# Expert weights of a mixture stage copied from table rows on chip instead of from copies in DRAM

## The chip, the cores and the metric

The kernel runs on one core of one Trainium2 chip. The metric is the time on the device of one execution, in microseconds (us), as the median of several runs. TensorE is called PE here, VectorE DVE, ScalarE ACT, GpSimd POOL; SP is the sync engine, whose queue issues most DMA transfers.

## The reference

Four layers with residual sums act on x of 16 x 256 tokens with 128 features: a state-space-like mixing layer, a mixture of 9 experts (two for each token), attention with 16 heads, and a mixture of 64 experts, eight for each token, with a shared expert. The change lies in the last one:

```python
aff = xf @ centroids.T                        # [tokens, 64]
_, idx = top_k(aff + expert_biases, 8)
w = sigmoid(take_along_axis(aff, idx)); w = w / (sum(w) + 1e-8)
cw = zeros((tokens, 64)).at[arange(tokens)[:, None], idx].add(w)
h = silu(einsum('td,edf->etf', xf, W_up))     # F = 64 for each expert
y = einsum('etf,efd->etd', h, W_down)
out = shared(xf) + einsum('etd,te->td', y, cw)
```

All 64 experts are computed for all tokens, and the weight of a token that didn't choose an expert is zero.

## The kernel before, in words

The last stage goes through eight tiles of 512 tokens. Tiles 0 and 1 and the last two are written out, the others run in a loop of two. A tile has 33 units: unit 0 is the shared expert, units 1 to 32 each hold a pair of experts, 2 x 64 features on 128 partitions. The tokens lie along the free axis.

For each unit PE multiplies three times into a PSUM bank (`e_up`, L2478 to L2480: the operands are split into a high and a low part), ACT takes the silu (`e_silu`, L1227), DVE multiplies with the weights of the two experts (`e_h`, L2004), ACT rounds the product to its high part (`e_hi`, L1238), DVE or POOL makes the low part (L2011, L927), and PE multiplies three times into the tile's output bank (`e_down`, L2496 to L2498), four units behind `e_up`.

The weights come as a table with one row for an expert and one column for a token, but `e_h` needs each row on 64 partitions. Before, this is done in two ways. In units 1 to 8 PE spreads the rows by a matmul with a 0/1 matrix (`selr` times `cwT`, L2483), into a bank of its own. For units 9 to 32, ACT copies the table to `cwS` (L1111); SP's queue writes it eight times to DRAM (`spread_rows`, L624; each copy is read for eight of the 64 partitions), waits until these have landed, and loads it in four pieces of six units (`load_rows`, L616) into three buffers of `cwB`. One load fills 128 partitions with 12 KB each. A buffer is loaded again when its last product is done, which SP waits for (L616, L642).

The table of tile t + 1 is made during tile t: layer norm and transposing (L1769, L2259), logits (L2267), then a list of small DVE steps, each put behind one unit by `STEP_AT`, and the table is turned by PE behind unit `X4_SPREAD` = 30 (L2273), copied by ACT to `cwT` and `cwS` (L1110, L1111), and taken over by SP. SP's queue works in this order: result of the tile before (L649), piece 4 of this tile, copies of the next tile's table, its pieces 1 to 3. Every engine works through its own list in order; the positions of the routing steps in it are numbers written by hand.

Of the kernel before, what the change touches and what calls it, by code (L numbers as in the profile page):

```python
# [54 lines left out]
def bass_two_layers(nc, x, W1, b1, W2, b2, W3, b3, Wr, Wg, Wu, Wd, WkT, WqT, WvT, WuT, kln_w, kln_b, qln_w, qln_b,  # L55
# [32 lines left out]
    with ExitStack() as ctx:  # L88
# [144 lines left out]
        def sb2(name, shape, dt):  # L233
# [64 lines left out]
        cwT = sb("cwT", [P, 2, TT], F32R)  # L298
# [7 lines left out]
        cwS = sb("cwS", [HB, TT], F32)  # L306
# [23 lines left out]
            "blk_xT", "blk_xh", "blk_xl", "blk_gu", "blk_silu", "blk_h", "blk_hT", "blk_hh", "blk_hl", "blk_y", "blk_yb"))  # L330
# [13 lines left out]
        u_up, u_cw, u_sg, u_h, u_hh, u_hl, u_dn, u_oT, u_y, u_T = (sem(n) for n in (  # L344
            "e_up", "e_weight", "e_silu", "e_h", "e_hh", "e_hl", "e_down", "e_outT", "e_y", "e_out_T"))
# [22 lines left out]
        DVE_S, DVE_D, DVE_D1 = 4, 19, 20  # L368
# [81 lines left out]
        BANKS_USED = [(use, u, bank_(u)) for u in range(NP2 + 1) for use, bank_, there in (  # L450
            ("up", up_bank, True), ("spread", spread_bank, 0 < u <= NS)) if there]

        def wait_bank(eng, t, use, u):

            n = BANKS_USED.index((use, u, up_bank(u) if use == "up" else spread_bank(u)))
            earlier = [(a, v, t) for a, v, k in BANKS_USED[:n] if k == BANKS_USED[n][2]]
            if not earlier:
                if isinstance(t, int) and t == 0:
                    return
                earlier = [(a, v, t - 1) for a, v, k in BANKS_USED if k == BANKS_USED[n][2]]  # L460
            a, v, t_of = earlier[-1]
            if v == 0:
                eng.wait_ge(u_sg0, t_of + 1)
            elif a == "spread" or broadcast_unit(v):
                eng.wait_ge(u_h, t_of * NP2 + v)
            else:
                eng.wait_ge(u_sg, t_of * NP2 + v)
# [5 lines left out]
        X4_TURN, X4_LOGITS, X4_SILU, X4_SPREAD = 11, 14, 17, 30  # L473
# [50 lines left out]
        def _(sp_):  # L524
# [2061 lines left out]
```

## Time and profile before

| | us |
|---|---|
| median of 3 runs | 1030.16 (1029.76 to 1031.01) |
| the profiled execution | 1027.82 |
| its span, first to last instruction | 1026.0 |
| PE busy in the span | 945.5 (92%) |
| DVE busy | 822.3 (80%) |
| ACT busy | 701.2 (68%) |
| POOL busy | 479.6 (47%) |

Busy time of PE counts overlapping matmuls once; their ends are modelled, so the distance between two starts says more than the length of one. The clock column is the TensorE clock that was granted, as a share of the full one. A wait is shown at the engine that stood still, with the one that ended it. For DMA, the share is the mean busy share of the core's 16 DMA engines; a share a little over 1 comes from packets that are put down to the slice in which they end. Time to landing runs from the issue on the queue to the last byte, so it holds what stood ahead in the queue.

### The profile page before, as it was taken

The numbers are of one execution on the slowest core, as the hardware profiler recorded it, in microseconds if no ns is written. First come the engines' busy times: TensorE is split into PE (matmuls) and PEld (weight loads), VectorE is DVE, ScalarE is ACT, GpSimd is POOL, SyncE is SP. The second block draws the span as 40 slices with busy tenths as digits, with TensorE's granted clock in tenths as the row PEclk, the third lists the DMA queues.
The fourth block names the chain that finished last, engine by engine and source line by source line (L and its number), as shares of the span: only waits on it lengthen the run. The fifth ranks groups of instructions, "written<-read, shape, count | busy, mean of one in ns | idle before, by whom it ended". The sixth has DMA issues, their size and how long they took to land.

```text
span 1026.0 us, 20126 instructions
## 1 busy us (share of the span) xinstructions
PE 945.5 (92%) x6082; PEld 752.8 (73%) x6115; DVE 822.3 (80%) x1938; ACT 701.2 (68%) x1394; POOL 479.6 (47%) x550
## 2 busy tenths in 40 slices
PE   3685999999789999999999979999999999999997
PEld 2564998999657777677777657777777777777786
DVE  6888777778778888888887668888788888887865
ACT  3763554555368777877777667777677778787775
POOL 3278771106556565655644304444444444443443
PEclk9666999999889999999999999999999999999999
DMA  8994332222201100110100019292929292939392
GB/s 254 400 388 166 111 93 67 73 61 67 61 21 32 32 22 22 32 32 22 27 27 12 1 32 214 65 230 58 232 57 221 68 215 71 209 77 213 76 213 55
DMA packets 69156, 110.99 MB, mean 108 GB/s; under 512 B 16784, under 2 KB 54707, under 8 KB 64963
## 3 DMA queue, kind: packets, MB, share of 16 engines
q1 hardware_dynamic: 64080, 100.72, 37.3%
q0 software_dynamic: 4384, 8.99, 3.0%
q8 instruction: 49, 0.80, 0.3%
q14 instruction: 49, 0.39, 0.1%
q10 hardware_dynamic: 594, 0.09, 0.0%
HBM read 70.90 MB, written 38.86 MB: 107 GB/s over the span
## 4 chain that ended last, share of the span: by engine, by line
PE 70%; DVE 16%; ACT 5%; DMA 4%; issue 3%; SPq 2%; DVEq 0%; POOLq 0%; ACTq 0%
PE ps L2496 5%; PE ps L2478 5%; PE ps L2480 5%; PE ps L2479 4%; PE ps L2498 4%; PE ps L2497 4%; PE ps L2199 3%; PE ps L2309 3%; PE ps L2331 3%; DVE nm L1919 3%; PE ps L2303 3%; DMA cwB<-cwd 3%; PE ps L2348 3%; PE ps L2177 2%; PE ps L2179 2%
## 5 line engine op out<-in xcount | busy, mean ns | idle before, releaser
L927 POOL TENSOR_TENSOR hl<-h,hh 128x512 fp32r<-128x512 f32 x128 | 168.0, 1313 | 255.2 <-ACT hh L1238 255.2
L1238 ACT ACTIVATE hh<-h 128x512 fp32r<-128x512 f32 (+1 forms) x264 | 165.3, 626 | 34.8 <-DVE h L2004 31.8
L2004 DVE TENSOR_TENSOR h<-ps,cwB 128x512 f32<-128x512 f32 x192 | 130.0, 682 | 45.6 <-ACT ps L1227 33.3
L1919 DVE TENSOR_REDUCE nm<-ps 128x4 f32<-128x512 f32 (+1 forms) x128 | 116.4, 952 | 38.0 <-PE ps L2331 35.9
L1227 ACT ACTIVATE ps<-ps 128x512 f32<-128x512 f32 x192 | 111.6, 581 | 36.0 <-PE ps L2480 35.2
L2478 PE MATMUL ps<-xh,wh 128*128 128x512 f32 x256 | 103.5, 404 | 0.0
L2496 PE MATMUL ps<-hh,wh 128*128 128x512 f32 x256 | 102.9, 402 | 0.6 <-POOL hl L927 0.6
L2011 DVE TENSOR_TENSOR hl<-h,hh 128x512 fp32r<-128x512 f32 (+1 forms) x136 | 96.1, 707 | 8.6 <-ACT hh L1238 7.4
L2480 PE MATMUL ps<-xh,wl 128*128 128x512 f32 x256 | 100.1, 391 | 0.0
L2479 PE MATMUL ps<-xl,wh 128*128 128x512 f32 x256 | 100.0, 391 | 0.0
L2498 PE MATMUL ps<-hh,wl 128*128 128x512 f32 x256 | 100.0, 391 | 0.0
L2497 PE MATMUL ps<-hl,wh 128*128 128x512 f32 x256 | 99.9, 390 | 0.0
L782 POOL DMA_INDIRECT yg<-ys,gps x64 | 62.9, 983 | 71.0 <-DMA ys<-yb 44.6
L704 POOL DMA_INDIRECT xs<-xo,posi x64 | 67.6, 1056 | 49.6 <-issue 49.3
L1123 ACT ACTIVATE pt<-ps 128x1024 f32<-128x1024 f32 x64 | 65.4, 1021 | 15.7 <-PE ps L2309 15.7
L1610 DVE TENSOR_TENSOR hb<-sg,ps 128x352 f32<-128x352 f32 x72 | 37.5, 521 | 34.2 <-ACT sg L1036 33.8
L1036 ACT ACTIVATE sg<-ps 128x352 f32<-128x352 f32 x72 | 33.4, 464 | 46.1 <-PE ps L2179 46.1
L2496 PEld LDWEIGHTS ps<-hh,wh 128*128 128x128 f32 x256 | 48.0, 187 | 20.2 <-POOL hl L927 7.1
L2199 PE MATMUL ps<-wd,hh 128*128 (+1 forms) x216 | 60.1, 347 | 1.9 <-DVE yb L1630 1.9
L2004 DVE TENSOR_TENSOR h<-sg,ps 128x512 f32<-128x512 f32 x64 | 43.6, 682 | 17.4 <-ACT sg L1227 17.1
L2478 PEld LDWEIGHTS ps<-xh,wh 128*128 128x128 f32 x256 | 48.3, 189 | 11.5 <-ACT sg L1227 2.6
L1227 ACT ACTIVATE sg<-ps 128x512 f32<-128x512 f32 x64 | 38.1, 596 | 26.8 <-PE ps L2480 26.8
(367 smaller groups left out, 2672.8 us busy)
## 6 DMA issues: line engine op xcount, KB each, us to landing
cwB<-cwd SPq DMA_DIRECT2D x32, 1536.0 KB, 15.3
ys<-zfill SPq DMA_DIRECT2D x13, 1536.0 KB, 22.8
cwd<-cwS SPq DMA_DIRECT2D x64, 96.0 KB
xb<-xs SPq DMA_DIRECT2D x72, 64.0 KB
ys<-yb SPq DMA_DIRECT2D x72, 64.0 KB
x_res<-in_L_attn_x_dram SPq DMA_DIRECT2D x4, 512.0 KB, 6.7
wst<-in_L_ffn_W_up_dram SPq DMA_DIRECT2D x32, 64.0 KB, 2.2
wst<-in_L_ffn_W_down_dram SPq DMA_DIRECT2D x32, 64.0 KB, 1.9
```

Of the source, the lines that this page charges most:

```text
L927: pool.tensor_tensor(hl4[:, slot(u), :], h4[:, slot(u), :], hh4[:, slot(u), :].bitcast(F32), op=ALU.subtract).then_inc(u_hlp, 1)
L1227: act.activation(up if broadcast_unit(u) else sg4[:, u % 3, :], up, ACT.Silu).then_inc(u_sg, 1)
L1238: act.activation(hh4[r, slot(u), :], h4[r, slot(u), :], ACT.Copy).then_inc(u_hh, 1)
L1919: ins = dve.tensor_reduce(nm[:, u, 4 * g:4 * g + 4], o, axis=AX.X, op=ALU.max, negate=True)
L2004: dve.tensor_tensor(h4[:, slot(u), :], first, second, op=ALU.mult).then_inc(u_h, 1)
L2011: dve.tensor_tensor(hl4[r, slot(u), :], h4[r, slot(u), :], hh4[r, slot(u), :].bitcast(F32), op=ALU.subtract).then_inc(u_hl, 1)
L2478: pe.matmul(o, hi, xh4[:, p, :], start=True, stop=False)
L2479: pe.matmul(o, hi, xl4[:, p, :], start=False, stop=False)
L2480: pe.matmul(o, lo, xh4[:, p, :], start=False, stop=True).then_inc(u_up, 1)
L2496: pe.matmul(o, hi, hh4[r, slot(u), :], start=u == 0, stop=False)
L2497: pe.matmul(o, hi, hl4[r, slot(u), :], start=False, stop=False)
L2498: ins = pe.matmul(o, lo, hh4[r, slot(u), :], start=False, stop=u == NU - 1)
```

## The change

All units of tiles 1 to 7 now take their weights from `cwB`; only tile 0 keeps the spread matmuls in units 1 to 8. `cwS` holds all 64 rows, twice (one for each parity of the tile). There are no copies in DRAM: a transfer reads one row of `cwS`, 2 KB in one partition, 64 times, and writes it to 64 partitions of a buffer, the lower or the upper half. A piece is now four units, so it takes eight such transfers; there are eight pieces a tile and four buffers (32 KB a partition, before 36). Tile 0 needs pieces 2 to 7 alone. The routing is moved: the table is turned behind unit 25, and the steps ahead of it are earlier; the statistics are taken behind unit 24 of the tile before. The low and high parts of the weights of units 1 to 8 are made for tile 0 alone, and the result is turned in the tile's own output bank rather than in bank 6. The up banks rotate over five in tiles 1 to 7.

```diff
-        NB = NP2 - NS
-        EP, EB = 2 * NS, 2 * NB
-        HB = 64
-        CWR = 8
-        NPC, NBUF = 4, 3
-        G = NB // NPC
-        assert EB <= HB and HB + 2 * EP <= P and NB % NPC == 0
-        cwd = nc.dram_tensor("cwd", [2, NPC, 2, CWR, G * TT], F32).ap()
+        EP = 2 * NS
+        HB = E2
+        NPC, NBUF = 8, 4
+        G = NP2 // NPC
+        P0 = NS // G
+        assert HB + 2 * EP <= P and NP2 % NPC == 0 and NS % G == 0 and NPC == 2 * NBUF
...
-        cwT = sb("cwT", [P, 2, TT], F32R)
+        cwT = sb("cwT", [P, TT], F32R)
...
-        cwS = sb("cwS", [HB, TT], F32)
+        cwS = sb("cwS", [HB, 2, TT], F32)
         cwB = sb("cwB", [P, NBUF, G, TT], F32)
...
-        def broadcast_unit(u):
-
-            return u > NS
+        def spread_unit(t, u):
+
+            return isinstance(t, int) and t == 0 and 0 < u <= NS
+
+        def buffer_of(piece):
+
+            return (piece + P0) % NBUF
 
         def rows_of_unit(u):
 
-            piece, j = divmod(u - NS - 1, G)
-            return piece, piece % NBUF, j
+            piece, j = divmod(u - 1, G)
+            return piece, buffer_of(piece), j
 
         def rows_loaded(piece, t):
 
-            twice = piece % NBUF + NBUF < NPC
-            return 16 * (2 * t + 1 + piece // NBUF if twice else t + 1)
-
-        def up_bank(u):
-
-            return u % 3 if u <= NS else (u - NS - 1) % 5
+            return 2 * G * 16 * (2 * t + piece // NBUF + (1 if buffer_of(piece) < NBUF - P0 else 0))
+
+        def up_bank(t, u):
+
+            if isinstance(t, int) and t == 0:
+                return u % 3 if u <= NS else (u - NS - 1) % 5
+            return u % 5
...
-        X4_TURN, X4_LOGITS, X4_SILU, X4_SPREAD = 11, 14, 17, 30
+        X4_TURN, X4_COPY, X4_LOGITS, X4_SILU, X4_SPREAD = 6, 7, 13, 15, 25
+
+        STATS_AT = 24
...
             def load_rows(t, piece):
 
-                sp_.dma_start(cwB[:, piece % NBUF, :, :].rearrange("p u t -> p (u t)"),
-                              cwd[t % 2, piece].rearrange("h r x -> (h r) x").unsqueeze(1).broadcast_to(
-                                  [2 * CWR, F2 // CWR, G * TT])).then_inc(rows_in[piece % NBUF], 16)
-
-            def spread_rows(t):
+                for j in range(G):
+                    for h in range(2):
+                        row = (2 * piece + h) * G + j
+                        sp_.dma_start(cwB[h * F2:(h + 1) * F2, buffer_of(piece), j, :],
+                                      cwS[row:row + 1, t % 2, :].unsqueeze(1).broadcast_to([1, F2, TT])).then_inc(
+                                          rows_in[buffer_of(piece)], 16)
+
+            def first_pieces():
+
+                sp_.wait_ge(d_cw, 1)
+                sp_.wait_ge(c_PV, 4 * B)
+                sp_.wait_ge(d_const, 2)
+                load_rows(0, P0)
+                load_rows(0, P0 + 1)
+                sp_.wait_ge(c_F1, 2 * B)
+                load_rows(0, P0 + 2)
+                sp_.wait_ge(c_F5, B)
+                load_rows(0, P0 + 3)
+
+            def early_pieces(t):
 
                 sp_.wait_ge(d_cw, t + 1)
-                for r in range(CWR):
-                    sp_.dma_start(cwd[t % 2, :, :, r, :].rearrange("k h x -> (k h) x"), cwS[0:EB, :]).then_inc(rows_out, 16)
-                sp_.wait_ge(rows_out, 16 * CWR * (t + 1))
                 for piece in range(NBUF):
-                    if t == 0 and piece == 0:
-                        sp_.wait_ge(c_PV, 4 * B)
-                        sp_.wait_ge(d_const, 2)
-                    if t == 0 and piece == 1:
-                        sp_.wait_ge(c_F1, 2 * B)
-                    if t == 0 and piece == 2:
-                        sp_.wait_ge(c_F5, B)
-                    if t > 0:
-                        last = max(k for k in range(NPC) if k % NBUF == piece)
-                        sp_.wait_ge(u_h, (t - 1) * NP2 + NS + (last + 1) * G)
+                    sp_.wait_ge(u_h, (t - 1) * NP2 + (piece + NBUF + 1) * G)
                     load_rows(t, piece)
 
-            def rows_again(t):
-
-                for piece in range(NBUF, NPC):
-                    sp_.wait_ge(u_h, t * NP2 + NS + (piece - NBUF + 1) * G)
-                    load_rows(t, piece)
-
-            spread_rows(0)
+            def late_piece(t, piece):
+
+                sp_.wait_ge(u_h, t * NP2 + (piece - NBUF + 1) * G)
+                load_rows(t, piece)
+
+            first_pieces()
             for t in range(T // TT):
                 if t > 0:
+                    late_piece(t, NBUF)
                     sp_.wait_ge(u_y, t)
                     sp_.dma_start(out_tok[:, (t - 1) * SUB:t * SUB, :], y4[:, (t - 1) % 2, :, :]).then_inc(o_out[(t - 1) % 2], 16)
-                rows_again(t)
+                for piece in range(NBUF + (1 if t > 0 else P0), NPC):
+                    late_piece(t, piece)
                 if t + 1 < T // TT:
-                    spread_rows(t + 1)
+                    early_pieces(t + 1)
...
-                    if u == 5 and S:
+                    if u == STATS_AT + 1 and S:
                         x4_rstd(t + 2, p)
...
             def x4_weights(n, p):
                 act.wait_ge(d_cT, n + 1)
-                if not (isinstance(n, int) and n == 0):
-                    act.wait_ge(rows_out, 16 * CWR * n)
-                act.activation(cwT[:, p, :], x4_bank(n)[:, :], ACT.Copy)
-                act.activation(cwS[:, :], x4_bank(n)[0:HB, :], ACT.Copy).then_inc(d_cw, 1)
+                if isinstance(n, int) and n == 0:
+                    act.activation(cwT[:, :], x4_bank(n)[:, :], ACT.Copy)
+                act.activation(cwS[:, p, :], x4_bank(n)[0:HB, :], ACT.Copy).then_inc(d_cw, 1)
...
-                    own.done(dve.tensor_tensor(g4[:, 5, :, 0:EP], g4[:, 4, :, 0:EP], inverse.broadcast_to([P, SUB, EP]), op=ALU.mult))
-                    pairs = g4[:, 4, :, EP:E2].rearrange("p s (k j h) -> p s k h j", k=NPC, h=2)
+                    pairs = g4[:, 4, :, :].rearrange("p s (k j h) -> p s k h j", k=NPC, h=2)
                     for half in range(2):
-                        dve.tensor_tensor(spread_columns()[:, :, :, half, :], pairs[:, :, :, half, :],
-                                          inverse.unsqueeze(3).broadcast_to([P, SUB, NPC, G]), op=ALU.mult)
-
-                def low_weights():
-                    own.need(own.n)
-                    dve.tensor_copy(cs[:, :, HB:HB + EP], cwh[:, :, 0:EP].bitcast(F32))
-                    dve.tensor_tensor(cs[:, :, HB + EP:HB + 2 * EP], g4[:, 5, :, 0:EP], cwh[:, :, 0:EP].bitcast(F32),
-                                      op=ALU.subtract).then_inc(d_cs, 1)
+                        ins = dve.tensor_tensor(spread_columns()[:, :, :, half, :], pairs[:, :, :, half, :],
+                                                inverse.unsqueeze(3).broadcast_to([P, SUB, NPC, G]), op=ALU.mult)
+                    ins.then_inc(d_cs, 1)
...
-                            times_silu, *total, scaled,
-                            then(lambda: dve.tensor_scalar(cwh[:, :, 0:EP], g4[:, 5, :, 0:EP], 0.0, None, ALU.add)), low_weights]
+                            times_silu, *total, scaled]
...
-            STEP_AT = (6, 12, 13, 15, 15, 16, 17, 18, 19, 20, 21, 22, 23, 24, 24, 25, 26, 27)
+            STEP_AT = (1, 8, 10, 14, 14, 15, 16, 17, 18, 18, 19, 20, 20, 21, 21, 22)
...
             def e_h(t, u):
                 dve.wait_ge(u_sg, t * NP2 + u)
-                if broadcast_unit(u):
+                if spread_unit(t, u):
+                    dve.wait_ge(gu_r, NBLK + u)
+                    first, second = sg4[:, u % 3, :], bank[spread_bank(u)]
+                else:
                     piece, buf, j = rows_of_unit(u)
-                    first, second = bank[up_bank(u)], cwB[:, buf, j, :]
+                    first, second = bank[up_bank(t, u)], cwB[:, buf, j, :]
                     if j == 0:
                         dve.wait_ge(rows_in[buf], rows_loaded(piece, t))
-                else:
-                    dve.wait_ge(u_cw, t * NS + u)
-                    first, second = sg4[:, u % 3, :], bank[spread_bank(u)]
                 if u >= 5 or not (isinstance(t, int) and t == 0):
...
-                dve.tensor_tensor(y4[:, p, :, :], bank[6][:, :].rearrange("p (k d) -> p k d", k=SUB),
+                dve.tensor_tensor(y4[:, p, :, :], bank[5 + 2 * p][:, :].rearrange("p (k d) -> p k d", k=SUB),
...
-            def x4_turned(n, free):
+            def x4_turned(n):
                 pe.wait_ge(d_xn, n + 1)
-                if free is not None:
-                    pe.wait_ge(u_y, free)
+                if not (isinstance(n, int) and n == 0):
+                    pe.wait_ge(d_cw, n)
...
-                if u > 0 and not broadcast_unit(u):
+                if spread_unit(t, u):
                     wait_bank(pe, t, "spread", u)
-                    pe.matmul(bank[spread_bank(u)][:, :], selr[:, 2 * u - 2:2 * u, :].rearrange("p e f -> p (e f)"), cwT[:, p, :],
-                              start=True, stop=True).then_inc(u_cw, 1)
+                    pe.matmul(bank[spread_bank(u)][:, :], selr[:, 2 * u - 2:2 * u, :].rearrange("p e f -> p (e f)"), cwT[:, :],
+                              start=True, stop=True).then_inc(gu_r, 1)
...
                 if u == 0 and not (isinstance(t, int) and t < 2):
-                    pe.wait_ge(u_oT, t - 1)
+                    pe.wait_ge(u_y, t - 1)
```

## Rows read from the trace of the kernel before

**Rows 1.** The page: span, and busy tenths in 40 slices

```profile
span 1026.0 us, 20126 instructions
...
PE   3685999999789999999999979999999999999997
...
DMA  8994332222201100110100019292929292939392
GB/s 254 400 388 166 111 93 67 73 61 67 61 21 32 32 22 22 32 32 22 27 27 12 1 32 214 65 230 58 232 57 221 68 215 71 209 77 213 76 213 55
```

**Rows 2.** The page: the chain that ended last, share by engine

```profile
PE 70%; DVE 16%; ACT 5%; DMA 4%; issue 3%; SPq 2%; DVEq 0%; POOLq 0%; ACTq 0%
```

**Rows 3.** Busy time in one whole tile: PE, PEld, DVE, ACT, POOL, clock, DMA share, GB/s

```profile
658.40:709.50 51.10, 50.40 (x228) 40.03 (x227) 43.56 (x92) 38.99 (x72) 22.26 (x19) 1.00 0.62 145
```

**Rows 4.** Timeline of PE, tile at 710 us: end of routing, unit 1

```profile
706.93 0.60 PE L2273 MATMUL ps<-ident,cs 128*128 128x128 f32 x4
...
711.52 0.40 PE L2478 MATMUL ps<-xh,wh 128*128 128x512 f32 x1
711.75 0.39 PE L2479 MATMUL ps<-xl,wh 128*128 128x512 f32 x1
711.98 0.39 PE L2480 MATMUL ps<-xh,wl 128*128 128x512 f32 x1
712.21 0.39 PE L2483 MATMUL ps<-cwT,selr 128*128 128x512 f32 x1
712.43 0.39 PE L2496 MATMUL ps<-hh,wh 128*128 128x512 f32 x1
712.66 0.39 PE L2497 MATMUL ps<-hl,wh 128*128 128x512 f32 x1
712.89 0.39 PE L2498 MATMUL ps<-hh,wl 128*128 128x512 f32 x1
713.11 0.39 PE L2478 MATMUL ps<-xh,wh 128*128 128x512 f32 x1
```

**Rows 5.** Busy time in stretches, columns as in rows 3

```profile
35.00:40.00 5.00, 2.36 (x8) 1.15 (x8) 4.66 (x19) 3.14 (x9) 0.00 (x0) 0.61 1.03 421
...
668.00:694.00 26.00, 25.30 (x120) 20.76 (x119) 21.51 (x48) 19.69 (x36) 11.57 (x11) 1.00 1.02 232
696.00:708.00 12.00, 12.00 (x54) 9.16 (x53) 11.86 (x25) 9.01 (x17) 5.28 (x4) 1.00 0.01 3
```

**Rows 6.** Waits, all engines: who for whom, us in total, times, longest

```profile
PE ps L2267 <- DVE xl L1780: 6.3, 7, 1.4
...
DVE h L2004 <- DMA cwB<-cwd: 5.2, 4, 1.8
```

**Rows 7.** Timeline of ACT at the same place

```profile
708.38 0.58 ACT L1110 ACTIVATE cwT<-ps 128x512 fp32r<-128x512 f32 x1
708.86 0.58 ACT L1111 ACTIVATE cwS<-ps 64x512 f32<-64x512 f32 x1
```

**Rows 8.** Groups of instructions of the last stage, shapes apart

```profile
L2483 PE MATMUL ps<-cwT,selr 128*128 128x512 f32 x64 | 25.2, 394 | 0.2 <-DVE h L2004 0.2
...
L1887 DVE TENSOR_SCALAR cwh<-g 128x64 fp32r<-128x64 f32 x7 | 4.8, 691 | 0.0
```

**Rows 9.** Timeline of SP's queue: first copies, and one whole tile

```profile
607.82 5.56 SPq L624 DMA_DIRECT2D cwd<-cwS  x8
...
709.47 5.40 SPq L624 DMA_DIRECT2D cwd<-cwS  x8
716.95 3.06 SPq L616 DMA_DIRECT2D cwB<-cwd  x3
729.74 0.40 SPq L649 DMA_DIRECT2D out_dram<-y  x1
736.03 0.53 SPq L616 DMA_DIRECT2D cwB<-cwd  x1
```

**Rows 10.** Waits of SP's queue

```profile
SPq L616 <- DMA cwd<-cwS: 17.0, 8, 2.6
```

**Rows 11.** DMA issues: KB each, median us from issue to landing

```profile
cwB<-cwd SPq DMA_DIRECT2D x32, 1536.0 KB, 15.3
ys<-zfill SPq DMA_DIRECT2D x13, 1536.0 KB, 22.8
...
cen_s<-in_L_ffn_centroids_dram SPq DMA_DIRECT2D x1, 32.0 KB, 2.2
ebi<-L_ffn_expert_biases_dram SPq DMA_DIRECT2D x1, 32.0 KB, 3.2
```

**Rows 12.** All instructions on cwB: ns min/median/max, first and last start

```profile
L2004 DVE TENSOR_TENSOR h<-ps,cwB x192: 626/683/694, 625.4 to 1016.4; 128x512 f32<-128x512 f32 x192
L616 SPq DMA_DIRECT2D cwB<-cwd x32: 515/580/1804, 615.5 to 992.8; - x32
...
DMA to landing us min/median/max: 9.5/15.3/23.2
```

**Rows 13.** Timeline of PE at the start of the stage

```profile
608.39 0.63 PE L2479 MATMUL ps<-xl,shh 128*64 128x512 f32 x1
608.82 0.63 PE L2480 MATMUL ps<-xh,shl 128*64 128x512 f32 x1
609.24 0.54 PE L2478 MATMUL ps<-xh,wh 128*128 128x512 f32 x1
```

More of the change, by code:

```diff
@@ L426, in tiles_of, with banks_used @@
             tile(last, 1, (last - 1, 0, last // 2), False, False)
-        def broadcast_unit(u):
-            return u > NS
+        def spread_unit(t, u):
+            return isinstance(t, int) and t == 0 and 0 < u <= NS
+        def buffer_of(piece):
+            return (piece + P0) % NBUF
         def rows_of_unit(u):
-            piece, j = divmod(u - NS - 1, G)
-            return piece, piece % NBUF, j
+            piece, j = divmod(u - 1, G)
+            return piece, buffer_of(piece), j
         def rows_loaded(piece, t):
-            twice = piece % NBUF + NBUF < NPC
-            return 16 * (2 * t + 1 + piece // NBUF if twice else t + 1)
-        def up_bank(u):
-            return u % 3 if u <= NS else (u - NS - 1) % 5
+            return 2 * G * 16 * (2 * t + piece // NBUF + (1 if buffer_of(piece) < NBUF - P0 else 0))
[3 more added lines that the diff above has]
+            return u % 5
         def spread_bank(u):
             return 3 + u % 2
-        BANKS_USED = [(use, u, bank_(u)) for u in range(NP2 + 1) for use, bank_, there in (
-            ("up", up_bank, True), ("spread", spread_bank, 0 < u <= NS)) if there]
+        def banks_used(t):
+            return [(use, u, up_bank(t, u) if use == "up" else spread_bank(u)) for u in range(NU) for use in ("up", "spread")
+                    if use == "up" or spread_unit(t, u)]
         def wait_bank(eng, t, use, u):
-            n = BANKS_USED.index((use, u, up_bank(u) if use == "up" else spread_bank(u)))
-            earlier = [(a, v, t) for a, v, k in BANKS_USED[:n] if k == BANKS_USED[n][2]]
+            here = banks_used(t)
+            n = next(n for n, (a, v, _) in enumerate(here) if (a, v) == (use, u))
+            earlier = [(a, v, t) for a, v, k in here[:n] if k == here[n][2]]
             if not earlier:
@@ L459, in wait_bank @@
                     return
-                earlier = [(a, v, t - 1) for a, v, k in BANKS_USED if k == BANKS_USED[n][2]]
+                earlier = [(a, v, t - 1) for a, v, k in banks_used(t - 1) if k == here[n][2]]
             a, v, t_of = earlier[-1]
@@ L463, in wait_bank @@
                 eng.wait_ge(u_sg0, t_of + 1)
-            elif a == "spread" or broadcast_unit(v):
+            elif a == "up" and spread_unit(t_of, v):
+                eng.wait_ge(u_sg, t_of * NP2 + v)
+            else:
                 eng.wait_ge(u_h, t_of * NP2 + v)
-            else:
-                eng.wait_ge(u_sg, t_of * NP2 + v)
         def x4_bank(n):
             return bank[3] if isinstance(n, int) and n == 0 else bank[6]
-        X4_TURN, X4_LOGITS, X4_SILU, X4_SPREAD = 11, 14, 17, 30
+        X4_TURN, X4_COPY, X4_LOGITS, X4_SILU, X4_SPREAD = 6, 7, 13, 15, 25
+        STATS_AT = 24
         def slot(u):
@@ L1220, in e_silu @@
                 r = slice(0, F2 if u == 0 else P)
-                up = bank[up_bank(u)]
+                up = bank[up_bank(t, u)]
                 if u == 0:
@@ L1226, in e_silu @@
                 else:
-                    act.activation(up if broadcast_unit(u) else sg4[:, u % 3, :], up, ACT.Silu).then_inc(u_sg, 1)
+                    act.activation(sg4[:, u % 3, :] if spread_unit(t, u) else up, up, ACT.Silu).then_inc(u_sg, 1)
             def e_hi(t, u):
@@ L1256, in act_tile @@
                         out_copy4(before[0], before[1])
-                    if u == X4_TURN and N:
+                    if u == X4_COPY and N:
                         x4_T(t + 1, 1 - p)
@@ L2043, in dve_tile @@
                         last_attended(u)
-                    if u == 3 and S:
+                    if u == STATS_AT and S:
                         x4_stats(t + 2, p)
@@ L2422, in pe_turn @@
                 if i == B - 1:
-                    x4_turned(0, None)
+                    x4_turned(0)
                 values(1)
@@ L2470, in e_up @@
                     pe.wait_ge(d_hl, t + 1)
-                    pe.wait_ge(d_cw, t + 1)
+                    if isinstance(t, int) and t == 0:
+                        pe.wait_ge(d_cw, 1)
                 wait_bank(pe, t, "up", u)
                 if u == 0:
-                    o, hi, lo = bank[up_bank(0)][0:F2, :], shh[:, 0:F2], shl[:, 0:F2]
+                    o, hi, lo = bank[up_bank(t, 0)][0:F2, :], shh[:, 0:F2], shl[:, 0:F2]
                 else:
                     c = slice((u - 1) * P, u * P)
-                    o, hi, lo = bank[up_bank(u)][:, :], wh[:, c], wl[:, c]
+                    o, hi, lo = bank[up_bank(t, u)][:, :], wh[:, c], wl[:, c]
                 pe.matmul(o, hi, xh4[:, p, :], start=True, stop=False)
@@ L2499, in e_down, with out_T @@
                 ins.then_inc(u_dn, 1)
-            def out_T(t):
+            def out_T(t, p):
                 pe.wait_ge(u_oT, t + 1)
-                if isinstance(t, int) and t == T // TT - 1:
-                    pe.wait_ge(u_y, t)
                 for k in range(SUB):
-                    ins = pe.transpose(bank[6][:, k * P:(k + 1) * P], oT4[:, k * P:(k + 1) * P], ident[:, :])
+                    ins = pe.transpose(bank[5 + 2 * p][:, k * P:(k + 1) * P], oT4[:, k * P:(k + 1) * P], ident[:, :])
                 ins.then_inc(u_T, 1)
@@ L2520, in pe_tile @@
                     if u == 7 and before is not None:
-                        out_T(before[0])
+                        out_T(before[0], 1 - p)
                     if u == X4_TURN and N:
-                        x4_turned(t + 1, t if before is not None else None)
+                        x4_turned(t + 1)
                     if u == X4_LOGITS and N:
```

19 lines of the change are left out of this document (9 added, 10 removed).

## The prediction

> **What bounds the kernel now.** I read the 40 slices first. From the 24th slice on, the last stage of the program, TensorE (PE) is at nine tenths and the DMA engines alternate between nine tenths and two or three [rows 1]. The chain of waits is 70% PE [rows 2]. The stage works through eight tiles of 512 tokens; in one whole tile of 51.1 us PE is busy for 50.4, VectorE (DVE) for 43.6, ScalarE (ACT) for 39.0 [rows 3]. The timeline of one unit shows matmuls every 0.227 us, three up, one spread, three down, with no gap [rows 4]. So PE sets the pace, and a matmul taken away from it is worth 0.227 us. The DMA engines work in bursts: full for some 26 us of a tile, then idle [rows 5].
>
> **What goes.** In tiles 1 to 7 the spread matmuls of units 1 to 8 go: 56 x 0.227 = **12.7 us** of PE; tile 0 keeps its eight. The logits waited 6.3 us in all for the low part of x, and DVE 5.2 us for late pieces [rows 6]; the routing steps start earlier now, so between none and all of these 11.5 us may go. ACT loses the copy to cwT, 0.58 us a tile [rows 7], DVE a rounding of 0.69 us and three small steps beside it [rows 8]. PE's 50.4 us cover both engines, so I count them at nothing; without that cover they would be worth a microsecond or two a tile. The statistics, the turning and the result's bank are moved, not added, and the waits that come with them (on the last tile's weights, on a result two tiles back) are for work that is done half a tile earlier: nothing. On SP's queue the eight copies to DRAM go, 5.4 us a tile [rows 9], with the 17.0 / 8 = 2.1 us until the last has landed [rows 10].
>
> **What comes.** A tile's weights are now 64 rows of 2 KB, each in one partition of cwS. One transfer reads one row 64 times and fills one half of a buffer: 64 x 2048 = 131,072 bytes. Eight make a piece of four units, 1,048,576 bytes. Tile 0 takes six pieces, the others eight: 62 pieces, 496 transfers, 65 MB, where 32 transfers moved 50 MB [rows 11].
> *Issue.* The nearest rows are the loads, 0.515 us of SP at best and 0.58 at the median [rows 12], and the copies to DRAM, 5.4 / 8 = 0.68 with the gaps [rows 9]. I take the loads' median: 64 x 0.58 = 37.1 us (43.2 by the copies), which with the result's 0.4 us fits a tile of about 49. In order on that queue stand the fifth piece (behind units 1 to 4), the result, pieces 6 to 8, then the wait for the next tile's weights, which are turned at unit 25 now. Units of 6 x 0.227 = 1.36 us put unit 1 of the next tile nine units later, 12.2 us. Turning and copying take 709.4 - 706.9 - 0.6 = 1.9 us [rows 4, 7], eight issues 4.7, landing about 2: some 3.5 us are left. At this price issue costs nothing.
> *Transfer.* The trace has no direct row: nothing in it reads a single partition of SBUF. Two rows bracket it. While zfill is written out, with all 128 partitions as source, the DMA engines are all busy (share 1.03) and move 421 GB/s; while cwB is loaded they are just as busy (1.02) and move 232 [rows 5]. [...] The fast end is 421 GB/s: a transfer takes 0.31 us and hides behind its own issue. The slow end is a row as one sixteenth of that, one engine's share, 26.3 GB/s: 4.98 us a transfer. Between them stands ebi, 32 KB copied from one short row to all partitions: it landed in 3.2 us, and cen_s, 32 KB of separate rows issued just before, in 2.2 [rows 11]. If that 1.0 us is the repeated row, one source gives 33 GB/s. That is next to the slow end, so I take **26.3 GB/s for each source row in flight**.
> How many rows are in flight? If the 64 packets are dealt over 16 engines, each has four of every transfer, in order. Engines that move together read one row at a time, or two where an engine starts the next early; engines that drift apart read more, as up to three pieces are queued. Time of a piece: with one row 39.9 us, two 19.9, three 13.3, six 6.6. Four units last 4 x 1.36 = 5.45 us, so with fewer than 7.3 rows the transfers set the time. I take the mean of two and three rows, 16.6 us.
> [...]
>
> **The sum.** The first copy goes out at 607.8 us now [rows 9], and the first load can go then. 62 x 16.6 = 1029 us of transfers follow back to back, since SP stays up to three pieces ahead and at its wait for unit 25 the tile's last piece is still in flight. Then 2 us of landing, and what follows the last piece: its first unit is three units ahead of the last product, 1016.4 - 3 x 1.36 = 1012.3, and from there 13.7 us to the end at 1026.0 [rows 1, 12]. 607.8 + 1029 + 2 + 13.7 = 1652.5. The profiled execution took 1027.8, 1.8 over its span, and the median of the runs, 1030.16, is 2.3 above that: **1657 us**. The 12.7 us saved on PE vanish, because PE, DVE and ACT all wait for weights. PE's granted clock may fall in the gaps; matmuls then come every 0.43 us, as at the stage's start [rows 13], 10.3 us for four units, still under 16.6.
> The forecast's own range runs from three rows (607.8 + 825 + 19.8 = 1453) to two (607.8 + 1234 + 19.8 = 1862).
>
> **Rivals.**
> *The loads stay hidden (20%, faster).* If many engines can read one partition at once, a transfer costs its issue, a piece 4.7 us against 5.45, and PE stays the bound: 1030.2 - 12.7 - (0 to 11.5) = 1006 to 1017, middle 1012. For it: the source is on chip, and zfill shows SBUF as a source at 421 GB/s [rows 5]. Against it: there each partition gave a 128th of that, and the ebi row. It decides from 1,048,576 bytes in 5.45 us, 192 GB/s. [...]
> *One row at a time (12%, slower still).* If the engines stay together, 62 x 39.9 = 2474 us and an end near 3102. For it: the load of cwB stays near half the fast rate over its whole burst, as if pairs of engines never came apart. Against it: SP's queue always holds the next transfers.
> *Issue becomes the bound (5%, slower).* One load's issue took 1.8 us [rows 12]. From 0.76 us on, 64 of them exceed 49 us; at 1.0 us a tile takes 64 and the end is near 1030 + 7 x 13 = 1121.
> *The changes cancel (3%).* The first piece of each tile comes 1.8 us late, and the 12.7 us are given back: 1030.
>
> **How the numbers follow.** The forecast has 60%, the rivals 20, 12, 5 and 3. About 0.2% (2 us) is what a measurement of this kernel tells from no change. Faster 0.20, same 0.03, slower 0.77. As cases of both signs hold most of the chance, the range runs from the bottom of the first rival to the top of the forecast's own, with a little room: 1005 to 1900. Left out are the single row and the forecast's slowest part, together about 2 in 10.
>
> **What would show it.** If the forecast is right, DVE's products wait for cwB by far the longest of all waits; the eight transfers of a piece take over 13 us together; the DMA share is near 1 over the whole stage at only 55 to 80 GB/s; PE is idle for half the stage or more, and its clock dips; SP waits for freed buffers. If the loads are hidden, the stage shows near 165 GB/s, PE stays at nine tenths, and a tile takes 48 to 50 us. If issue binds, SP's transfers stand end to end while the DMA share is low. The prediction is wrong if one partition feeds many engines at over 190 GB/s, or if only one row at a time is read.

## The result, and the profile after

The changed kernel took 1805.45 us in the median (1797.21 to 1812.52) where the kernel before took 1029.79 beside it: 1.7535 times as long, 95% interval 1.7497 to 1.7573. The forecast was 1657 us, as the end of a chain of transfers of which only a few can be read at a time.

The page of the changed kernel, with the span, the 40 slices (now 45 us each) and the chain that ended last by engine, against [rows 1, 2]:

```profile
span 1800.6 us, 20347 instructions
...
PE   5699998999999844453443544444434435435444
...
PEclk8689998999999977676676676666776767766766
DMA  9922221110100499999999999899899899999996
GB/s 315 359 92 75 70 58 41 30 25 24 30 26 7 25 57 56 58 57 60 57 56 61 56 57 60 55 56 56 58 56 56 58 57 56 56 60 56 58 59 44
...
SPq 57%; PE 25%; issue 7%; DVE 7%; ACT 2%; DMA 1%; POOL 1%; DVEq 0%; POOLq 0%; ACTq 0%
```

The last stage begins in the 14th slice. From the 15th on PE is at three to five tenths, its granted clock is down to six or seven tenths, and the DMA engines are at eight or nine tenths, but at 55 to 61 GB/s until the last slice: busy and slow. The chain of waits lies on SP's queue for 57%; it was 70% PE.

Busy time in two stretches, columns as in [rows 3, 5]: the writing of zfill, and a stretch inside the last stage.

```profile
35.00:40.00 5.00, 1.83 (x8) 1.02 (x8) 4.67 (x18) 3.08 (x8) 0.00 (x0) 0.68 1.02 420
...
800.00:1000.00 200.00, 89.92 (x294) 67.99 (x294) 61.52 (x137) 53.16 (x96) 30.25 (x24) 0.69 0.91 58
```

The zfill stretch is what it was, 420 GB/s at a share of 1.02. In the last stage a share of 0.91 moves 58 GB/s; [rows 5] had 232.

All instructions on the weight buffer cwB, with what DVE waited for ahead of the product, and the time from issue to landing; against [rows 12]:

```profile
L626 SPq DMA_DIRECT2D cwB<-cwS x496: 521/2312/4108, 608.0 to 1778.7; - x166
L2006 DVE TENSOR_TENSOR h<-ps,cwB x248: 620/684/693, 631.5 to 1791.2; 128x512 f32<-128x512 f32 x124
...
  DMA cwB<-cwS: 494.4, 38
  issue: 327.2, 24
...
DMA to landing us min/median/max: 6.5/8.9/10.5
```

There are 496 transfers, as counted. Their issues run from 608.0 to 1778.7 us, so one starts every 2.365 us, and 131,072 bytes in that time are 55 GB/s, a piece of eight 18.9 us. (The 58 GB/s of the stretch hold the stored results too; below, the distance between transfers and the stretch are told apart.) DVE stood still for 494 us for the transfers; the 327 us beside it, in 24 stops, have no cause in the profile, but the timeline shows them at the same place, the first product of a piece: 38 + 24 = 62 stops, one for each piece. An issue itself takes 2.31 us of SP where it took 0.58. SP waits for nothing in its program meanwhile, so it seems to stand in the issue until the queue takes the transfer: with 8.9 us to landing, about 8.9 / 2.365 = 3.8 transfers are in the queue. SP's own waits in the last stage are one for the first table and, at the end, one of 16.9 us for the last result:

```profile
SPq L666 <- DVE y L2021: 16.9, 1, 16.9
SPq L626 <- ACT cwS L1121: 3.8, 1, 3.8
```

The timeline of DVE shows one piece and the starts of the next two: four products 1.2 to 1.8 us apart, then a gap until the next piece has landed.

```profile
931.13 0.69 DVE L2006 TENSOR_TENSOR h<-ps,cwB 128x512 f32<-128x512 f32 x1 [13.68 <-DMA cwB<-cwS]
...
932.94 0.68 DVE L2006 TENSOR_TENSOR h<-ps,cwB 128x512 f32<-128x512 f32 x1
...
934.14 0.68 DVE L2006 TENSOR_TENSOR h<-ps,cwB 128x512 f32<-128x512 f32 x1
...
935.34 0.69 DVE L2006 TENSOR_TENSOR h<-ps,cwB 128x512 f32<-128x512 f32 x1
949.63 0.69 DVE L2006 TENSOR_TENSOR h<-ps,cwB 128x512 f32<-128x512 f32 x1 [13.61 <-DMA cwB<-cwS]
...
968.14 0.69 DVE L2006 TENSOR_TENSOR h<-ps,cwB 128x512 f32<-128x512 f32 x1 [13.19 <-DMA cwB<-cwS]
```

The distance from piece to piece is 18.5 us; where the tile's result is stored in between it is a little over 20. PE at the same place: it stops after an `e_up`, as the `e_down` that is next in its list waits 9.3 us for the low part that DVE makes. It comes back with 0.43 us from one matmul to the next, as in [rows 13]; the granted clock from 950.9 to 952.5 us is 0.50.

```profile
941.30 0.39 PE L2483 MATMUL ps<-xh,wl 128*128 128x512 f32 x1
950.98 0.80 PE L2499 MATMUL ps<-hh,wh 128*128 128x512 f32 x1 [9.29 <-DVE hl L2013]
951.57 0.63 PE L2500 MATMUL ps<-hl,wh 128*128 128x512 f32 x1
952.00 0.63 PE L2501 MATMUL ps<-hh,wl 128*128 128x512 f32 x1
```

### The profile page after: what moved, and what is told of

It reads as the page before. It is cut to its first block, busy times and chain, and to the rows that moved or that the text cites. A ratio compares the mean times of both kernels' runs of the same rounds, so it can differ in the third digit from the quotient of the medians.

```text
span 1800.6 us, 20347 instructions
## 1 busy us (share of the span) xinstructions
PE 1076.5 (60%) x6026; PEld 838.1 (47%) x6059; DVE 816.0 (45%) x1909; ACT 700.9 (39%) x1387; POOL 481.0 (27%) x550
## 4 chain that ended last, share of the span: by engine, by line
SPq 57%; PE 25%; issue 7%; DVE 7%; ACT 2%; DMA 1%; POOL 1%; DVEq 0%; POOLq 0%; ACTq 0%
SPq L626 56%; PE ps L2201 2%; PE ps L2311 2%; PE ps L2333 2%; PE ps L2305 2%; PE ps L2350 1%; DVE nm L1921 1%; PE ps L2179 1%; PE ps L2181 1%; PE ps L2180 1%; PE ps L2187 1%; PE ps L2287 1%; PE ps L2302 1%; PE ps L2326 1%; SPq L659 1%
## 5 line engine op out<-in xcount | busy, mean ns | idle before, releaser
L2006 DVE TENSOR_TENSOR h<-ps,cwB 128x512 f32<-128x512 f32 x248 | 168.7, 683 | 824.4 <-DMA cwB<-cwS 494.4
L2499 PE MATMUL ps<-hh,wh 128*128 128x512 f32 x256 | 139.6, 545 | 588.0 <-DVE hl L2013 588.0
L1237 ACT ACTIVATE ps<-ps 128x512 f32<-128x512 f32 x248 | 144.0, 581 | 60.1 <-PE ps L2483 58.9
L2500 PE MATMUL ps<-hl,wh 128*128 128x512 f32 x256 | 126.4, 494 | 0.0
L2481 PE MATMUL ps<-xh,wh 128*128 128x512 f32 x256 | 124.6, 487 | 0.0
L2501 PE MATMUL ps<-hh,wl 128*128 128x512 f32 x256 | 124.3, 486 | 0.0
L2501 PEld LDWEIGHTS ps<-hh,wl 128*128 128x128 f32 x256 | 64.3, 251 | 17.3
L2500 PEld LDWEIGHTS ps<-hl,wh 128*128 128x128 f32 x256 | 66.5, 260 | 12.1
L2482 PEld LDWEIGHTS ps<-xl,wh 128*128 128x128 f32 x256 | 60.7, 237 | 13.4
L2483 PEld LDWEIGHTS ps<-xh,wl 128*128 128x128 f32 x256 | 59.4, 232 | 15.1
```

The source lines that it names most:

```text
L1237: act.activation(sg4[:, u % 3, :] if spread_unit(t, u) else up, up, ACT.Silu).then_inc(u_sg, 1)
L2006: dve.tensor_tensor(h4[:, slot(u), :], first, second, op=ALU.mult).then_inc(u_h, 1)
L2481: pe.matmul(o, hi, xh4[:, p, :], start=True, stop=False)
L2482: pe.matmul(o, hi, xl4[:, p, :], start=False, stop=False)
L2483: pe.matmul(o, lo, xh4[:, p, :], start=False, stop=True).then_inc(u_up, 1)
L2499: pe.matmul(o, hi, hh4[r, slot(u), :], start=u == 0, stop=False)
```

## The experiments

Theory A goes a step beyond the forecast, which gave each row in flight 26.3 GB/s of its own: a group of source partitions shares one read path of some 28 GB/s (half of the 55), and only paths that are read at the same moment add up. Rival B: it is not the source; each row by itself, the 64 partitions written, the 2 KB packets or the issue on SP set 2.3 us for a transfer. A time without an interval is that of a single run; the ten runs of the changed kernel lie within 1%.

**Order alone.** The four transfers of the lower half go first, then the four of the upper half, so neighbouring partitions are read one after the other. The half of the partitions that is written now changes after four transfers, too; nothing else differs.

```diff
-                for j in range(G):
-                    for h in range(2):
+                for h in range(2):
+                    for j in range(G):
```

> The only edit is the order of the eight transfers of a piece: the four rows of the lower half first, then the four of the upper half (before: alternating). Theory A: four neighbouring partitions share one read path of about 28 GB/s, and only the paths that the transfers in flight touch add up. The changed kernel then has two paths in use (131,072 bytes every 2.33 us = 56 GB/s); here the four or so transfers in flight mostly lie in one group, so 28 to 40 GB/s, a piece 26 to 37 us, the whole 2250 to 2950 us. Rival B: each source row has its limit by itself, or the 64 partitions written, the 2 KB packets or the queue's issue set 2.33 us a transfer. None of these changes with the order: 1800 us, within 2%.

Measured: 2658.22 us. The same stretch as above, and the issues and landing of cwB:

```profile
800.00:1000.00 200.00, 48.73 (x166) 36.89 (x166) 33.09 (x64) 29.35 (x53) 15.76 (x12) 0.61 0.88 33
```

```profile
L626 SPq DMA_DIRECT2D cwB<-cwS x496: 521/4814/5024, 605.6 to 2628.4; - x166
...
DMA to landing us min/median/max: 7.1/15.3/17.8
```

A transfer every (2628.4 - 605.6) / 495 = 4.09 us, 32 GB/s. Rows, sizes and issues are those of the changed kernel, so the order decides. By itself this run leaves open whether it is the order of the reads or of the writes. The next one settles that: it writes in the same order as this one, reads other partitions, and takes 1592 us. With the two, rival B falls: which partitions are read next to each other in time decides.

**Rows 8 partitions apart.** The table's columns are put in another order before it is turned, and the loops go as above, so four transfers in a row read four groups of four partitions.

```diff
-                        row = (2 * piece + h) * G + j
+                        row = (h * G + j) * NPC + piece
...
-                    return cs[:, :, 0:HB].rearrange("p s (k h j) -> p s k h j", k=NPC, h=2)
+                    return cs[:, :, 0:HB].rearrange("p s (h j k) -> p s k h j", k=NPC, h=2)
```

> The table's rows are put in another order: the eight rows of a piece lie 8 partitions apart, and the lower half is loaded first, so any four transfers in a row read four different groups of four partitions. Sizes, packets, destinations and the number of transfers stay. Theory A: about four transfers are in flight (landing 8.9 us, one every 2.33 us), so four paths, 112 GB/s, a transfer every 1.17 us, a piece 9.3 us, and 608 + 62 x 9.3 + 18 = 1203 us; 1100 to 1350 if the number in flight is not quite four. Rival B (row, destination, packet or issue): unchanged, 1800 us.

Measured: 1591.81 us. In the right direction, but far from 1203.

```profile
800.00:1000.00 200.00, 109.85 (x357) 82.81 (x356) 67.68 (x136) 63.54 (x115) 37.35 (x30) 0.72 0.92 70
```

```profile
L626 SPq DMA_DIRECT2D cwB<-cwS x496: 521/1864/3812, 606.5 to 1569.9; - x166
...
DMA to landing us min/median/max: 6.4/7.4/9.4
```

A transfer every 1.95 us, 67 GB/s (70 in the stretch): with 28 GB/s for a path, 2.4 paths are in use and not four. Landing (7.4 us) over distance (1.95) gives again 3.8 transfers in the queue. So the part of the expectation that took all transfers in the queue to be read at once is wrong.

**Rows 32 partitions apart.** The upper half's rows lie exactly 32 above the lower half's (the table's columns are put in that order before it is turned); the order of the transfers is that of the changed kernel, in turn, and so is the order of the writes.

```diff
-                        row = (2 * piece + h) * G + j
+                        row = (h * NPC + piece) * G + j
```

> Order of transfers as in the changed kernel (lower and upper half in turn), but the upper half's rows lie exactly 32 partitions above the lower half's. Four neighbours are still together. If a read path is shared by four neighbours and also by the four that lie 32 above, then a piece has one path instead of two: a transfer every 4.7 us, less where a piece ends, 2500 to 2950 us. If a path belongs to four neighbours alone: two paths as in the changed kernel, 1800 us.

Measured: 2862.64 us.

```profile
800.00:1000.00 200.00, 44.37 (x151) 33.25 (x149) 24.93 (x45) 24.97 (x45) 13.14 (x10) 0.62 0.89 29
```

```profile
L626 SPq DMA_DIRECT2D cwB<-cwS x496: 521/4843/5032, 608.3 to 2830.4; - x166
...
DMA to landing us min/median/max: 7.1/17.4/18.8
```

A transfer every 4.49 us, 29 GB/s, one path for the whole piece: partitions that differ by 32 share it. The time is near that of the prediction's rival "one row at a time" (3102 us), but placement brings it, with 17.4 / 4.49 = 3.9 transfers in the queue.

**Rows 96 partitions apart.** The same with the upper half's rows in partitions 96 to 127, for which cwS takes all 128 partitions of the turned table.

```diff
-                        row = (2 * piece + h) * G + j
+                        row = h * 96 + piece * G + j
...
-        cwS = sb("cwS", [HB, 2, TT], F32)
+        cwS = sb("cwS", [P, 2, TT], F32)
```

> As the kernel with the upper half's rows 32 partitions above the lower half's (2863 us), but 96 above: partitions 0 to 31 and 96 to 127. The table copy to cwS takes all 128 partitions. If partitions of the upper 64 have read paths of their own, a piece has two again: 1780 to 1830 us, as in the changed kernel. If a path is shared by all partitions that are a multiple of 32 apart: 2860 us as there.

Measured: 1822.96 us, the two paths are back (58 GB/s in the changed kernel):

```profile
800.00:1000.00 200.00, 82.34 (x266) 62.53 (x266) 57.20 (x122) 48.48 (x87) 27.70 (x22) 0.67 0.90 57
```

The three placements together: with the upper half's rows 4 partitions above the lower half's the stretch has 58 GB/s, with 32 above 29, with 96 above 57. So a group of four and the one that lies 32 above are on one path here, and the groups 4 above and 96 above each on another path than the first. One path measured 29 GB/s as a source; the next piece lies in another group of four, so the ends of pieces may overlap.

**Eight groups instead of four.** The eight rows of a piece lie 4 partitions apart; the loops are those of the second experiment.

```diff
-                        row = (2 * piece + h) * G + j
+                        row = piece // 4 * 32 + (h * G + j) * 4 + piece % 4
```

> The eight rows of a piece lie in eight different groups of four (4 partitions apart), where the kernel with rows 8 partitions apart (1592 us) had four groups, each used twice. If there the groups were what held it back, eight instead of four give much: under 1350 us. If an engine works only on the packets of about two transfers at a time, so that two to three rows are in flight however they lie: 1540 to 1620 us, as there.

Measured: 1647.16 us, no better than four groups (65 GB/s in the stretch against 70).

```profile
800.00:1000.00 200.00, 101.75 (x332) 76.48 (x332) 63.67 (x133) 59.15 (x106) 34.55 (x28) 0.72 0.89 65
```

So the groups are not what held the second experiment at 2.4 paths.

**Half transfers.** As the second experiment, but each transfer is cut in two, 32 partitions each, and all four rows of a half are read before their second parts.

```diff
-                for h in range(2):
+                for h, f in ((0, 0), (0, 1), (1, 0), (1, 1)):
                     for j in range(G):
...
-                        sp_.dma_start(cwB[h * F2:(h + 1) * F2, buffer_of(piece), j, :],
-                                      cwS[row:row + 1, t % 2, :].unsqueeze(1).broadcast_to([1, F2, TT])).then_inc(
+                        half = F2 // 2
+                        p0 = h * F2 + f * half
+                        sp_.dma_start(cwB[p0:p0 + half, buffer_of(piece), j, :],
+                                      cwS[row:row + 1, t % 2, :].unsqueeze(1).broadcast_to([1, half, TT])).then_inc(
```

> Rows 8 partitions apart, and each transfer cut in two (32 partitions, 65,536 bytes, two packets for each engine if they are dealt evenly), ordered so that four transfers in a row read four different groups; twice as many transfers. If the bytes or packets that an engine has in the air are the limit, twice as many rows are in the air: a piece falls from 15.2 us to between 9.3 (its 16 issues at 0.58) and 11, the whole to 1200 to 1320 us. If the number of transfers in flight is the limit, or the groups: 1592 us or more.

Measured: 1400.2 us.

```profile
800.00:1000.00 200.00, 134.60 (x436) 101.94 (x436) 85.64 (x176) 77.46 (x140) 45.10 (x36) 0.78 0.94 87
```

```profile
L628 SPq DMA_DIRECT2D cwB<-cwS x992: 502/696/1977, 607.5 to 1381.5; - x199
...
DMA to landing us min/median/max: 3.5/3.9/5.2
```

Twice as many transfers, and faster: 0.78 us for 65,536 bytes, 84 GB/s (87 in the stretch), three paths at 28 each. The expectation of 1200 to 1320 was missed, but not its sign. A guess that fits: engines work on a short stretch of their own list, so that rows have to change within that stretch to be read together; no run shows such a stretch or its length.

**One row in DRAM.** The table is written once to DRAM, and the eight transfers of a piece read their row there. Packets and what is written stay.

```diff
+        cwd = nc.dram_tensor("cwd", [2, E2, TT], F32).ap()
...
-                                      cwS[row:row + 1, t % 2, :].unsqueeze(1).broadcast_to([1, F2, TT])).then_inc(
+                                      cwd[t % 2, row:row + 1, :].broadcast_to([F2, TT])).then_inc(
...
                 sp_.wait_ge(d_cw, t + 1)
+                sp_.dma_start(cwd[t % 2], cwS[:, t % 2, :]).then_inc(rows_out, 16)
+                sp_.wait_ge(rows_out, 16 * (t + 1))
```

> The table is written once to DRAM (one transfer of 64 rows), and the eight transfers of a piece read their row there, 64 times each; what is written, the packets and the number of transfers stay as in the changed kernel, and the wait for the copy (about 3 us a tile) is added. Theory A says that the source's partition was the limit: it is gone, and the time falls by far, to 1050 to 1400 us depending on how fast one DRAM row is read by all engines (the one row read like that, ebi, gave about 33 GB/s; with four in flight over 100). If the 64 partitions written, the 2 KB packets or the issue set the pace: 1800 us or some 20 more. If any single row, wherever it lies, is read at 28 GB/s one or two at a time: 1800 or slower.

Measured: 1018.6 us, faster than both kernels, so it was run again.

> The kernel with one table copy in DRAM and eight transfers a piece once more, now timed in five rounds. One look gave 1018.6 us beside 1029.1. If the one look stands: 1016 to 1021 us, a ratio of 0.987 to 0.992. What is removed from PE (56 matmuls, 12.7 us) is then nearly all kept once the loads are hidden. If it was a lucky look: 1025 to 1031.

Measured: 1020.65 us beside 1030.29, ratio 0.9907, 95% interval 0.9891 to 0.9924. All on cwB, and busy time in two tiles, of the timed run:

```profile
L628 SPq DMA_DIRECT2D cwB<-cwd x496: 444/597/1593, 610.2 to 999.0; - x166
...
  ACT ps L1246: 34.0, 65
...
  DMA cwB<-cwd: 0.2, 1
...
DMA to landing us min/median/max: 2.7/3.2/4.6
```

```profile
660.00:760.00 100.00, 98.79 (x439) 76.89 (x438) 89.16 (x177) 77.13 (x141) 46.31 (x37) 1.00 0.58 177
```

An issue is back at 0.597 us, a transfer lands in 3.2, DVE waited for a transfer once, 0.2 us, and PE is busy for 98.8 of 100 us. What changed against 1805 us is the memory that the row is read from, with one copy a tile to bring it there. The 64 partitions written, the packets, the count and the issue are cleared: with all of them as they were, an issue takes 0.6 us instead of 2.3.

**Copies in DRAM, one load a piece.** Four transfers write eight copies of the table, a piece is one load of 1 MB, and the routing is four units earlier.

```diff
+                for j in range(G):
+                    sp_.dma_start(cwd[t % 2, :, :, :, j * TT:(j + 1) * TT].rearrange("k h r x -> (k h) r x"),
+                                  cwS[j * 2 * NPC:(j + 1) * 2 * NPC, t % 2, :].unsqueeze(1).broadcast_to(
+                                      [2 * NPC, CWR, TT])).then_inc(rows_out, 16)
```

> The copies in DRAM are put back, and the rest of the change stays: four transfers write the 64 rows eight times each to DRAM, and a piece of four units is one load of 1,048,576 bytes to 128 partitions, as in the kernel before. The routing is moved four units earlier so that the first piece of a tile comes in time. Theory: then the loads are hidden again (1 MB at 232 GB/s is 4.5 us against 5.45 for four units) and the change gives what it removes from PE: 12.7 us and up to 11.5 us of waits, 1006 to 1017 us. If the earlier steps or a late first piece cost as much as the spread matmuls did: 1025 to 1045 us.

Measured: 1031.63 us, ratio 1.0019 (1.0005 to 1.0032). The loads are hidden (DVE waited 1.2 us for them in all), yet nothing is gained. Where the loop begins its second pass DVE stands for 15.5 us, in the kernel with one copy for 2.5; these 13 us are more than the 11 us between the two times. The timeline of DVE there, and busy time around it:

```profile
813.23 0.68 DVE L2016 TENSOR_TENSOR h<-ps,cwB 128x512 f32<-128x512 f32 x1
821.92 0.69 DVE L2023 TENSOR_TENSOR hl<-h,hh 128x512 fp32r<-128x512 f32 x1 [8.01 <-issue]
830.12 0.69 DVE L2016 TENSOR_TENSOR h<-ps,cwB 128x512 f32<-128x512 f32 x1 [7.51 <-issue]
```

```profile
810.00:815.00 5.00, 5.00 (x23) 3.86 (x22) 3.81 (x5) 4.16 (x8) 3.38 (x3) 1.00 1.04 236
815.00:820.00 5.00, 2.94 (x13) 2.09 (x12) 0.00 (x0) 1.79 (x4) 0.09 (x1) 1.00 1.02 220
820.00:825.00 5.00, 2.33 (x6) 1.43 (x6) 0.69 (x1) 0.00 (x0) 0.00 (x0) 0.83 1.05 224
825.00:830.00 5.00, 0.09 (x1) 0.00 (x0) 0.00 (x0) 0.00 (x0) 0.00 (x0) 0.50 0.77 161
830.00:835.00 5.00, 3.19 (x9) 2.28 (x10) 4.70 (x9) 2.01 (x4) 1.32 (x1) 0.50 0.01 3
```

DVE stands for 8.0 and 7.5 us, in the second stop ACT and POOL too, and the profile names no releaser. The DMA engines are full in the first, and the second ends when they have emptied. Three runs looked for the cause.

Each load cut into four, one for each unit:

```diff
-                sp_.dma_start(cwB[:, buffer_of(piece), :, :].rearrange("p u t -> p (u t)"),
-                              cwd[t % 2, piece].rearrange("h r x -> (h r) x").unsqueeze(1).broadcast_to(
-                                  [2 * CWR, F2 // CWR, G * TT])).then_inc(rows_in[buffer_of(piece)], 16)
+                for j in range(G):
+                    sp_.dma_start(cwB[:, buffer_of(piece), j, :],
+                                  cwd[t % 2, piece, :, :, j * TT:(j + 1) * TT].rearrange("h r x -> (h r) x").unsqueeze(1).broadcast_to(
+                                      [2 * CWR, F2 // CWR, TT])).then_inc(rows_in[buffer_of(piece)], 16)
```

> The kernel with eight copies in DRAM (1031.6 us), with each 1 MB load cut into four, one for each unit: 262,144 bytes, 128 partitions, 2 KB packets instead of 8 KB. In that kernel the engines stood still once for some 15 us near the end of the loop's first pass, ended by nothing that the profile shows, while the DMA engines were full. If the large packets in the queues hold up what the engines wait for there (their code): the stall shrinks to the 2 to 3 us of the other kernels, 1015 to 1020 us. If it comes from the routing steps being four units earlier or from the copies: 1028 to 1034 us as there.

Measured: 1028.13 us, ratio 0.999 (0.9973 to 1.0007); the two stops are 6.4 and 5.7 us, so large packets are at most a part of it.

The kernel with one table in DRAM, with the earlier routing:

```diff
-        X4_TURN, X4_COPY, X4_LOGITS, X4_SILU, X4_SPREAD = 6, 7, 13, 15, 25
+        X4_TURN, X4_COPY, X4_LOGITS, X4_SILU, X4_SPREAD = 4, 5, 9, 11, 21
...
-            STEP_AT = (1, 8, 10, 14, 14, 15, 16, 17, 18, 18, 19, 20, 20, 21, 21, 22)
+            STEP_AT = (1, 6, 7, 10, 10, 11, 12, 13, 14, 14, 15, 16, 16, 17, 17, 18)
```

> The kernel with one table copy in DRAM (1020.7 us) with the routing four units earlier, as the kernels with eight copies have it. If the earlier routing is what brings the one stall of 12 to 15 us in which DVE is held by nothing that the profile shows: 1028 to 1034 us. If the eight copies and the fuller DMA engines bring it: 1016 to 1022 us.

Measured: 1020.14 us. DVE's stop at the turn of the loop is 3.1 us, and 2.5 us with the later routing. The earlier routing is not the cause in this kernel.

The kernel with copies, with the routing where the change has it (the same two lines the other way round):

> The kernel with eight copies in DRAM and one load a piece (1031.6 us), with the routing where the change puts it, four units later. The first piece of a tile then lands later: 2 us of turning, 8 of copies, some 6 of loading against 12.2 us, so 3 to 4 us lost in each of seven tiles, 21 to 28 us. If the stall of 15 us belongs to the copies: 1048 to 1060 us. If it belonged to the earlier routing: 1035 to 1046 us.

Measured: 1057.69 us, of it 31.1 us of DVE waiting for late pieces, and stops of 2.4 and 7.9 us at the same place in the program. So the long stop does not come with the earlier routing. Nor are eight copies needed for it: at the same place DVE stands for 6.4 us in the changed kernel, which has no copy (DMA share 0.93 there), and for 2.5 in the kernel before, which has eight (share 0.47 there).

The DMA packets in the traces say more. In all 16 stops of this place that have no releaser (the changed kernel and every experiment but the half transfers), and in that of the kernel before, an 8 KB packet of the kind "instruction" (queue 14) starts 1.9 to 2.6 us ahead of the end of the stop. Stops of 2.4 to 3.1 us have it 0.4 to 0.9 us after DVE stopped, those of 5.1 to 8.6 us 3.1 to 6.7 us after. A guess that fits: engines wait for their next instructions, whose load starts late behind the data transfers. No edit has tested it, and the packets do not name the engine that they are for.

## Why the prediction was right, and where it missed

- **The transfers set the time, and what PE saves vanishes.** Right. The DMA share of 0.91 at 58 GB/s, PE idle for more than half of the stage, and DVE's product held by the weights came as described. The kernel with the row in DRAM is 9.6 us faster than the kernel before, where matmuls of 12.7 us were taken away; no run tells them from the waits that were moved with them.
- **26.3 GB/s for each source row in flight.** Right in size: one path by itself gave 29 GB/s, two 55. It was taken from 421 GB/s over 16 engines. But the limit belongs to a group of partitions and not to a row: with about four transfers in the queue each time, the rows of one group one after the other gave 32 GB/s and rows 32 apart 29. A rate that each row has of its own would have given 55 in both, as in the changed kernel. The row that seemed to support it, ebi, is no price of a repeated row either: at 33 GB/s a transfer of 131,072 bytes would take 4.0 us, and with the row in DRAM it landed in 3.2, all included.
- **The mean of two and three rows in flight.** This is the term that was mis-sized: 18.9 us a piece instead of 16.6, and 62 x 2.3 = 143 of the 148 us between 1657 and 1805. The end "two rows" (1862) was nearer. The piece's eight rows lie in two groups, so while one piece is read two paths are the most that it can use, however many rows are in flight. Where neighbours in time lie in different groups, the second experiment, 67 GB/s are 2.6 times 26.3: the mean, a guess between two counts, would have been about right there. Why not four, with 3.8 transfers in the queue, is open; half transfers raised it to 84 GB/s.
- **Issue costs nothing.** Right as a price, 0.58 forecast and 0.597 with the row in DRAM. But the sign "SP waits for freed buffers" did not come: in the changed kernel SP spent its time in issues of 2.31 us.
- **The 3.5 us left for the first piece.** Enough, as far as it can be seen: with the row in DRAM and a copy ahead of it DVE lost 0.2 us.
- **The rival on the other side.** 1006 to 1017, if many engines could read one partition at once. They could not: 55 GB/s in the changed kernel, where 192 were needed. With the row in DRAM the loads are hidden as this rival has it, and that gave 1020.65, just above its range.

## What to carry to other kernels

Transfers that copy single partitions of SBUF to many went at the rate of the read paths that their sources lie on, here 28 to 29 GB/s for each path in use, with the DMA engines at nine tenths. Rows in DRAM were not held to that (177 GB/s in the stretch from 660 to 760 us): here a copy through DRAM and back was cheaper by far than the way on chip, 1020.65 us against 1805.45. When DMA engines look full, set GB/s beside the share, and ask how many places are read at one moment; a single change in the order of the transfers tells.

## What the runs showed of the hardware that was not expected

The read paths were seen through order and placement alone, in the same stretch each time: 58 GB/s with two groups in turn, 33 with a group at a time, 29 with rows 32 apart, 57 again with rows 96 apart. Four different groups in turn gave 70, and 87 with half as many bytes in a transfer. A row in DRAM needed no copies: 64 reads of one row by each of eight transfers a piece went as fast as they were issued, one in 0.597 us. And the turn of the loop cost more where the DMA engines were busier: DVE stood there for 10 to 15.5 us in the experiments with eight copies (DMA share 0.84 to 1.04 in their stops of 5.7 us and more), for 6.4 us in the changed kernel (0.93), and for 2.5 to 3.1 in those with one copy (0.54 to 0.76). In each stop a packet of instructions started about 2 us ahead of its end.
